# A gated-scan and quantised-product kernel on Trainium2: opening in fours and closing slots of their own

## The chip, the core and the metric

One core of one Trainium2 chip runs the whole kernel. The metric is the device time of one launch in microseconds; before the change it is the median of three runs. The engines are named as in the profile: PE is TensorE, DVE VectorE, ACT ScalarE, POOL GpSimd, SP the engine that issues most DMAs.

## What is computed

x is (2, 8192, 512) in float32, the weights 512x512. From the reference, with the sub-functions' code put in one row:

```python
a = layernorm(x)
z = sigmoid(a @ W_z + b_z)              # W_z: W_zf and W_zs side by side, W_h likewise
h = scan(h[t] = (1 - z[t]) * h[t-1] + z[t] * (a @ W_h + b_h)[t])
y = sigmoid(h @ W_g + b_g) * h
x = x + layernorm(y)
t = layernorm(x) @ hadamard(512)
scale = clip(max(abs(t), axis=-1), 1e-05) / 7
q = clip(round(t / scale), -8, 7) * scale
out = x + layernorm(q @ ternary(weight).T)
```

## The kernel before

The tokens are cut in 128 tiles of 128 (numbered k), four to a chunk; chunks of the two batch rows alternate, so tiles 0 to 3 are of the one and 4 to 7 of the other. The first half of the work has channels on the partitions: a chunk's x is normalised, split in an f16 high and low half (`x_hi`, `x_lo`), transposed by DMA (`x_transposed`) and lies as xT; slot s then computes one block of 128 channels for the whole chunk. A product of such halves (`three`) is 12 matmuls of 128x512: z in bank Z, h in bank H, the gate in bank G. ScalarE makes the sigmoids, VectorE the scan, the low half of the state and `gated` (y). In the second half a tile is 128 tokens: y is transposed on TensorE to bank Y, `batch` and GpSimd's `rstds` give the layer norms' factors for all four norms at once (columns x, y, t, ffn), `t_sum` makes x + norm(y), `norm_t` its norm, GpSimd's butterflies and a 128-block product the Hadamard transform, then `levels_max`, `levels_scale`, `levels_inverse` (VectorE), `levels` (ScalarE, adds a magic number that rounds), `levels_narrowed` (GpSimd, to bf16), `levels_transposed` (DMA, to qT), `ffn` (TensorE, bank F; then VectorE multiplies by the weights' scales and sums), `ffn_spread`, `norm_ffn` (ScalarE, ffn_normed), `last_sum`. The last 10 tiles (`wide`) are transposed by TensorE and use the whole 512x512 Hadamard matrix instead of butterflies.

Each engine runs `slot(s, j)` for s = −5 to 141, all of them in one order written out by hand; a stage of tile k stands in slot k minus its offset (z, h: 0; gate −4; y's transpose −8; t −9; Hadamard −12; ffn −13; its norm −14). Slots 24 to 119 are a loop of eight slots to a pass, the rest is unrolled. Slots from −5 to 7 also hold, in `ahead(s)`, the preparation: the column sums of the squared weights (`norm`, squares by ScalarE), powers of two that scale each column (`powers`, `scale`), the high and low halves of the weights (`hi_half`, `lo_half`), the inverse scales by column (`column`). All engines wait by semaphores only. A bank of PSUM is used again when the last reader of its tile is done: so ffn of tile k waits for `fn_ready` of tile k − 1, y's transpose for `t_ready` of tile k − 1.

## Time and profile before

| | us |
|---|---|
| median of three runs | 1338.23 (1338.2 to 1339.14) |
| the profiled run | 1340.56 |
| its span on the core | 1338.6 |
| TensorE busy | 1251.0 (93%) |
| VectorE, GpSimd, ScalarE busy | 1148.6, 1042.3, 1038.7 |

The span runs from the first to the last instruction of the profiled run. Busy is the time in which an engine has a piece of work; a busy matmul engine may still run at its lower clock.

### The profile page before, as it was taken

How to read it: one execution, taken by the hardware profiler on the slowest of the kernel's cores; microseconds unless marked ns; L12 is line 12 of the kernel's file. 1: busy time of each engine (PE TensorE's matmuls, PEld its weight loads, DVE VectorE, ACT ScalarE, POOL GpSimd, SP SyncE). 2: the span in 40 equal slices, each digit the busy share in tenths (PEclk: the TensorE clock that was granted, in tenths of full speed). 3: DMA queues.
4: the chain of work that ended last, by engine and by line, in shares of the span. 5: the costliest groups of instructions: out<-in, count | busy, mean ns of one | idle time of the engine just before them, and what ended most of it. 6: DMA issues, size and time to landing. Idle time of an engine off the chain costs nothing. (4 is left out here: it accounts for less than half of the span.)

```text
span 1338.6 us, 27055 instructions
## 1 busy us (share of the span) xinstructions
PE 1251.0 (93%) x6621; PEld 633.8 (47%) x6741; DVE 1148.6 (86%) x2655; ACT 1038.7 (78%) x1822; POOL 1042.3 (78%) x2166
## 2 busy tenths in 40 slices
PE   1789999999999999999999999999999999999853
PEld 0335554555555555555555555554545454545431
DVE  4686899999999999999999999999999999887763
ACT  4445888888888888888888888888888888887763
POOL 2313788888888888888888888888888888888664
PEclk9989999999999999999999999999999999999997
DMA  7622345655544455555544555555445554443221
GB/s 214 166 63 63 73 94 136 121 139 119 140 117 107 119 138 119 136 121 134 122 109 117 131 125 130 127 128 129 114 109 125 129 125 98 94 107 64 68 62 57
DMA packets 368410, 153.51 MB, mean 115 GB/s; under 512 B 332124, under 2 KB 334568, under 8 KB 368360
## 3 DMA queue, kind: packets, MB, share of 16 engines
q1 hardware_dynamic: 364736, 148.43, 47.9%
q10 hardware_dynamic: 3624, 4.53, 1.1%
q8 instruction: 17, 0.28, 0.1%
q14 instruction: 33, 0.27, 0.1%
HBM read 38.08 MB, written 33.55 MB: 54 GB/s over the span
## 5 line engine op out<-in xcount | busy, mean ns | idle before, releaser
L951 PE MATMUL bankZ<-xT,wz_hi 128*128 128x512 f16 x1024 | 308.1, 383 | 19.7 <-DMA xT<-x_split 19.7
L951 PE MATMUL bankH<-xT,wh_hi 128*128 128x512 f16 x1024 | 304.6, 379 | 0.0
L518 ACT ACTIVATE bankG<-bankG,raw_biases,inverse_scales 128x512 f32<-128x512 f32 x128 | 96.2, 752 | 149.6 <-PE bankG L951 149.6
L951 PE MATMUL bankG<-h_hi,wg_hi 128*128 128x512 f16 x512 | 194.6, 380 | 3.6 <-DVE h_lo L758 2.6
L951 PE MATMUL bankZ<-xT,wz_lo 128*128 128x512 f16 x512 | 195.6, 382 | 0.0
L951 PE MATMUL bankG<-h_lo,wg_hi 128*128 128x512 f16 x512 | 194.8, 380 | 0.0
L951 PE MATMUL bankG<-h_hi,wg_lo 128*128 128x512 f16 x512 | 194.8, 380 | 0.0
L951 PE MATMUL bankH<-xT,wh_lo 128*128 128x512 f16 x512 | 194.0, 379 | 0.0
L424 POOL TENSOR_SCALAR q<-q_plus_magic 128x512 bf16<-128x512 f32 x128 | 191.7, 1498 | 0.0
L559 ACT ACTIVATE q_plus_magic<-bankK,magic,q_inverse 128x512 f32<-128x512 f32 x128 | 99.6, 778 | 74.8 <-DVE q_inverse L817 74.8
L951 PEld LDWEIGHTS bankH<-xT,wh_hi 128*128 128x128 f16 x1024 | 100.3, 98 | 121.1 <-issue 0.5
L843 DVE TENSOR_TENSOR_SCAN h_scaled<-one_minus_z,h_scaled,bankH 128x512 f32<-128x512 f32 x120 | 152.2, 1268 | 0.6
L389 POOL TENSOR_TENSOR rsqrt<-var_eps,minus_half 128x4 f32<-128x4 f32 (+2 forms) x147 | 140.3, 954 | 11.5
L951 PEld LDWEIGHTS bankZ<-xT,wz_hi 128*128 128x128 f16 x1024 | 100.7, 98 | 101.7 <-issue 17.3
L767 DVE SCALAR_TENSOR_TENSOR bankF<-bankF,w_row 128x512 f32<-128x512 f32 x128 | 89.4, 698 | 61.6 <-PE bankF L967 61.6
L967 PE MATMUL bankF<-ternary,qT 128*128 128x512 bf16 x393 | 108.6, 387 | 34.7 <-ACT ffn_normed L593 28.2
L806 DVE TENSOR_REDUCE absmax<-bankK 128x1 f32<-128x512 f32 x128 | 88.5, 692 | 32.8 <-PE bankK L1021 17.3
L836 DVE SCALAR_TENSOR_TENSOR bankH<-bankH,h_bias,z 128x512 f32<-128x512 f32 x128 | 96.0, 750 | 17.7 <-PE bankH L951 17.5
L387 POOL TENSOR_TENSOR var_eps<-mean_var,eps 128x4 f32<-128x4 f32 (+2 forms) x147 | 29.6, 201 | 104.3 <-DVE mean_var L801 82.1
L545 ACT ACTIVATE z<-bankZ,z_bias,z_scale 128x512 f32<-128x512 f32 x128 | 99.5, 777 | 12.2 <-PE bankZ L951 12.2
L568 ACT ACTIVATE tn<-x_ring,minus_mean_rstd,rstd 128x512 f32 (+1 forms) x128 | 103.8, 811 | 0.4 <-POOL minus_mean_rstd L398 0.4
L593 ACT ACTIVATE ffn_normed<-bankF,minus_mean_rstd,rstd 128x512 f32<-128x512 f32 x128 | 98.6, 771 | 5.7 <-POOL minus_mean_rstd L398 4.9
(148 smaller groups left out, 3014.8 us busy)
## 6 DMA issues: line engine op xcount, KB each, us to landing
x_ring<-in_x SPq DMA_DIRECT2D x32, 1024.0 KB, 5.8
out_dram<-x_ring SPq DMA_DIRECT2D x128, 256.0 KB, 2.2
xT<-x_split SPq DMA_TRANSPOSE x128, 3.2
qT<-q SPq DMA_TRANSPOSE x128, 2.4
tT<-t_split SPq DMA_TRANSPOSE x118, 3.1
raw_g<-in_W_g ACTq DMA_DIRECT2D x1, 1024.0 KB, 10.7
x_ring<-in_weight ACTq DMA_DIRECT2D x1, 1024.0 KB, 7.2
y<-in_W_zf ACTq DMA_DIRECT2D x1, 512.0 KB, 6.9
```

The source lines that it names most:

```text
L389: gp.tensor_tensor(rt[:, cols_], ve[:, cols_], mhalf[:, cols_], ALU.pow).then_inc(pool, 1)
L424: gp.tensor_scalar(q16[:, :], qv[:, :], MAGIC, None, ALU.subtract).then_inc(q_ready, 1)
L518: nc.scalar.activation(pG[:, :], pG[:, :], ACT.Sigmoid, bias=raw_b[:, 2, b:b + 1], scale=inv[:, 2, b:b + 1]).then_inc(gate_ready, 1)
L545: nc.scalar.activation(z_sb[:, :], pZ[:, :], ACT.Sigmoid, bias=z_bias[:, 0, b:b + 1], scale=z_scale[:, 0, b:b + 1]).then_inc(z_ready, 1)
L559: nc.scalar.activation(qv[:, :], pK[:, :], ACT.Identity, bias=magic[:, 0:1], scale=qi[:, kj:kj + 1]).then_inc(qv_ready, 1)
L568: nc.scalar.activation(tn[:, :], x_tile(k), ACT.Identity, bias=nb[:, bj, 2:3], scale=rs[:, bj, 2:3]).then_inc(tn_ready, 1)
L593: nc.scalar.activation(fn[:, :], pF[:, :], ACT.Identity, bias=nb[:, bj, 3:4], scale=rs[:, bj, 3:4]).then_inc(fn_ready, 1)
L767: v.scalar_tensor_tensor(pF[:, :], pF[:, :], 1.0, w_row[:, :], ALU.mult, ALU.mult, accum_out=y_sum[:, 1, :]).then_inc(f_ready, 1)
L836: v.scalar_tensor_tensor(pH[:, :], pH[:, :], h_bias[:, b:b + 1], z_sb[:, :], ALU.add, ALU.mult).then_inc(zh_ready, 1)
L843: v.tensor_tensor_scan(hs[:, c, b, :], a_sb[:, :], pH[:, :], 0.0 if first else hs[:, c, b, D - 1:D], ALU.mult, ALU.add).then_inc(h_ready, 1)
L951: last = nc.tensor.matmul(ps[:, :], *operands[n], start=n == 0, stop=n == 3 * NB - 1)
L967: last = nc.tensor.matmul(pF[:, :], qT[:, p, b * P:(b + 1) * P], tern[:, b, :], start=b == 0, stop=b == NB - 1)
```

## The change

*The opening.* Slots now start at 0. In front of them each engine has an `opening()`. SP loads x chunk 0, the two halves of W_z and of W_h (which ScalarE's queue loaded), and chunk 1, and then transposes tiles 0 to 3, which do not wait for one another; W_g's load follows. VectorE takes bn_stats of four tiles, GpSimd computes their factors in one chain of four columns (`first_rstds`), ScalarE normalises into banks A, K, G, A, and the halves lie in four places (`x_halves`). The squares of W_z are made in four blocks on ScalarE, those of W_h on GpSimd, and the halves and scales of the weights go by blocks, too. Tiles 4 and 5 are normalised, split and transposed at the end of slot 1, tiles 6 and 7 at the end of slot 2 (`first_tiles`). g's squares take the row scale as they are made in slot 1; its scaling is one pass in slot 3, its high half in slot 4.

*The closing.* Slots from 128 on, one more than before, use a `tail()` with an order of its own on each engine but SP. ffn alternates between banks Z and F (`f_bank`), and y between H and Y (`y_bank`), for the tiles that come in these slots, so that each waits for tile k − 2. For the ten wide tiles the levels stay in float32 with bits set such that their upper half is the bf16 number (`level_bits`); TensorE transposes them to bank T and ScalarE copies and shifts them into qT (`levels_copied`), in place of GpSimd's narrowing and the DMA.

The main slots' orders, 8 to 127, are otherwise as they were.

```diff
+LEVEL_BITS = 0x4040
+LEVEL_STEP = 2.0 ** -6
...
+    def first_tiles(s):
+
+        return (2 * s + 2, 2 * s + 3) if isinstance(s, int) and 1 <= s <= NB // 2 else ()
...
+        def f_bank(k):
+            return pZ if f_tail(k) and (k - N - FF) % 2 == 0 else pF
...
+        def y_bank(k):
+            return pH if y_tail(k) and (k - N - YT) % 2 == 0 else pY
...
+            return (pA, pK, pG, pA, pA, pK, pA, pK)[k] if opened(k) else pA
...
-            for s in range(LOOP1, LAST + 1):
-                slot(s, s % BODY)
+            for s in range(LOOP1, LAST + 2):
+                (tail if s >= N else slot)(s, s % BODY)
...
                 sp.wait_ge(xs_ready, k + 1)
-                if after(k, 1):
+                if NB <= k < OPEN:
+                    sp.wait_ge(xT_in, NB * 16)
+                elif k >= OPEN:
                     sp.wait_ge(xT_in, k * 16)
...
+            def opening():
+                load(0, 0)
+                halves(raw_z, W_zf, W_zs, got_z)
+                halves(raw_h, W_hf, W_hs, got_h)
+                load(0, 1)
+                for k in range(NB):
+                    x_transposed(k, k)
+                sp.dma_start(raw_g[:, :, :], W_g.rearrange("(k p) n -> p k n", p=P)).then_inc(got_g, 16)
+                sp.wait_ge(x_in[0], 16)
+                load(1, 0)
...
+            def opening():
+                first_rstds(0)
+                gp.wait_ge(got_h, 32)
+                for b in range(NB):
+                    gp.tensor_tensor(sq_h[:, b, :], raw_h[:, b, :], raw_h[:, b, :], ALU.mult).then_inc(squares_h, 1)
+                first_rstds(1)
...
+            def tail(s, j):
+                if s == N:
+                    t_mean(s + TM, j + TM - LT)
+                if active(s + TB) and not wide(s + TB):
+                    butterfly_1(s + TB)
+                    butterfly_2(s + TB)
+                if active(s + FA):
+                    ffn_mean(s + FA, j + FA - LF)
+                if in_batch(s):
+                    ffn_eps(s, j)
+                    rstds(s, j)
+                if active(s + TM + 1):
+                    t_mean(s + TM + 1, j + TM + 1 - LT)
+                if active(s + QC) and not wide(s + QC):
+                    levels_narrowed(s + QC)
...
+            def levels_copied(k):
+                act.wait_ge(qv_ps, k - WIDE + 1)
+                act.wait_ge(f_ps, k - 1)
+                nc.scalar.activation(qT[:, k % 2, :], pT16, ACT.Copy, scale=1.0 / LEVEL_STEP,
+                                     bias=-3.0 / LEVEL_STEP).then_inc(qT_ready, 1)
...
+            def opening():
+                act.wait_ge(got_z, 32)
+                for b in range(NB):
+                    nc.scalar.activation(sq_z[:, b, :], raw_z[:, b, :], ACT.Square).then_inc(squares, 1)
+                for k in range(NB):
+                    norm_x(k, k, None, None)
+                    x_hi(k, k)
+                hi_half(0, raw_z, wz_hi)
...
+            def opening():
+                for k in range(NB):
+                    first_stats(k)
+                first_batch(0)
+                ve_.wait_ge(got_brow, 32)
+                link(v.scalar_tensor_tensor(b_row[:, :], b_row[:, :], 2.0, b_row[:, :], ALU.mult, ALU.mult))
+                link(v.tensor_scalar(b_row[:, :], b_row[:, :], TINY, None, ALU.max))
+                ve_.wait_ge(norms, 1)
+                powers(0, rows[:, 0, :], pZ[:, :])
+                for b in range(NB):
+                    if b % 2 == 0:
+                        x_lo(b // 2, b // 2)
+                    scale_block(0, b, raw_z, rows[:, 0, :])
+                for k in (2, 3):
+                    x_lo(k, k)
+                lo_half(0, raw_z, wz_hi, wz_lo)
+                ve_.wait_ge(norms, 2)
+                link(v.scalar_tensor_tensor(rows[:, 1, :], pH[:, :], 2.0 * D, b_row[:, :], ALU.mult, ALU.add))
+                powers(1, rows[:, 1, :], rows[:, 1, :])
+                for b in range(NB):
+                    scale_block(1, b, raw_h, rows[:, 1, :])
+                z_columns()
+                lo_half(1, raw_h, wh_hi, wh_lo)
+                h_columns()
...
+                    if f_tail(k):
+                        pe.wait_ge(a_ready, N)
+                        pe.wait_ge(fn_ready, k - 1)
+                    elif after(k, 1):
                         pe.wait_ge(fn_ready, k)
...
+                if s > N:
+                    ffn(s + FF - 1, (j + FF - 1) % 2)
+                    y_transposed(s + YT - 1, (j + YT - 1) % BODY)
+                hadamard_product(s, j)
+                gate_product(s, j, slice(0, 4))
+                t_transposed(s, j)
+                levels_transposed(s + HD - 1)
+                gate_product(s, j, slice(4, 3 * NB))
```

ScalarE in the opening, before the change (L468 squares, L527 and L586 the norm and high half of x, L472 high halves of the weights):

```order
L468 ACTIVATE h_lo<-y 128x2048 [waits got_z]
L527 ACTIVATE bankA<-x_ring,minus_mean_rstd,rstd 128x512 [waits nb_ready]
L586 ACTIVATE x_split<-bankA 128x512 [waits xn_ready]
L468 ACTIVATE h_lo<-y 128x2048 [waits got_h]
L472 ACTIVATE wz_hi<-y 128x2048 [waits scaled]
L527 ACTIVATE bankK<-x_ring,minus_mean_rstd,rstd 128x512 [waits nb_ready]
L586 ACTIVATE x_split<-bankK 128x512 [waits xn_ready]
L472 ACTIVATE wh_hi<-y 128x2048 [waits scaled]
L527 ACTIVATE bankA<-x_ring,minus_mean_rstd,rstd 128x512 [waits xs_ready,nb_ready]
L586 ACTIVATE x_split<-bankA 128x512 [waits xT_in,xn_ready]
```

And with the change (L744 squares, L626 and L689 norm and high half, L570 weights):

```order
L744 ACTIVATE h_lo<-y 128x512 [waits got_z]
L744 ACTIVATE h_lo<-y 128x512 x3
L626 ACTIVATE bankA<-x_ring,first_minus_mean_rstd,first_rstd 128x512 [waits nb_open]
L689 ACTIVATE x_split<-bankA 128x512 [waits xn_ready]
L626 ACTIVATE bankK<-x_ring,first_minus_mean_rstd,first_rstd 128x512 [waits nb_open]
L689 ACTIVATE x_split<-bankK 128x512 [waits xn_ready]
L626 ACTIVATE bankG<-x_ring,first_minus_mean_rstd,first_rstd 128x512 [waits nb_open]
L689 ACTIVATE t_split<-bankG 128x512 [waits xn_ready]
L626 ACTIVATE bankA<-x_ring,first_minus_mean_rstd,first_rstd 128x512 [waits xs_ready,nb_open]
L689 ACTIVATE tT<-bankA 128x512 [waits xn_ready]
L570 ACTIVATE wz_hi<-y 128x512 [waits scaled] x4
L570 ACTIVATE wh_hi<-y 128x512 [waits scaled] x4
```

The four tiles now stand in a row ahead of all high halves, with the squares of W_z alone before them.

ScalarE in a closing slot without a gate, before (L574 `t_spread`, L579 `ffn_spread`, L534 `t_hi`, L559 `levels`, L593 `norm_ffn`, L568 `norm_t`):

```order
L574 ACTIVATE squares_out,mean_var<-x_ring,mean_var 128x512 [waits mean_t,t_ready]
L579 ACTIVATE squares_out,mean_var<-bankF,mean_var 128x512 [waits mean_f]
L534 ACTIVATE tT<-bankA 128x512 [waits had_ps,tT_ps]
L559 ACTIVATE q_plus_magic<-bankK,magic,q_inverse 128x512 [waits q_ready,qi_ready]
L593 ACTIVATE ffn_normed<-bankF,minus_mean_rstd,rstd 128x512 [waits out_ready,nb_ready]
L568 ACTIVATE tn<-x_ring,minus_mean_rstd,rstd 128x512 [waits tT_ps,nb_ready]
```

And with the change (L669 `norm_t`, L675, L680 the spreads, L702 `norm_ffn`, L695 `levels_copied`, L633 `t_hi`, L660 `levels`):

```order
L669 ACTIVATE tn<-x_ring,minus_mean_rstd,rstd 128x512 [waits tT_ps,nb_ready]
L675 ACTIVATE squares_out,mean_var<-x_ring,mean_var 128x512 [waits mean_t,t_ready]
L680 ACTIVATE squares_out,mean_var<-bankZ,mean_var 128x512 [waits mean_f]
L702 ACTIVATE ffn_normed<-bankF,minus_mean_rstd,rstd 128x512 [waits out_ready,nb_ready]
L695 ACTIVATE qT<-bankT 128x512 [waits f_ps,qv_ps]
L633 ACTIVATE tT<-bankA 128x512 [waits had_ps,tT_ps]
L660 ACTIVATE q_plus_magic<-bankK,magic_bits,q_inverse 128x512 [waits qv_ps,qi_ready]
```

norm_ffn moved ahead of the levels, behind the spread of a newer tile, and the levels' copy came in.

VectorE in the same kind of slot, before (L763 `last_sum`, L767 `ffn`, L773 `y_stats`, L799 and L801 `batch`, L806 to L817 the levels' scale, L786 `t_lo`, L822 `t_sum`):

```order
L763 TENSOR_TENSOR x_ring<-x_ring,ffn_normed 128x512 [waits fn_ready]
L767 SCALAR_TENSOR_TENSOR bankF,y_sums<-bankF,w_row 128x512 [waits f_ps]
L773 BN_STATS bn_stats<-bankY 128x6 [waits mv_ready,yT_ps]
L799 MEMSET carrier 128x1 [waits nb_ready,stat_y]
L801 BN_AGGR mean_var<-bn_stats 128x2
L806 TENSOR_REDUCE absmax<-bankK 128x1 [waits had_ps]
L812 TENSOR_SCALAR q_scale<-absmax 128x1 [waits amax_ready]
L817 RECIPROCAL q_inverse<-q_scale 128x1 [waits qs_ready]
L786 TENSOR_TENSOR tT<-bankA,tT 128x512 [waits tT_hi_ready]
L822 SCALAR_TENSOR_TENSOR x_ring,y_sums<-bankY,rstd,x_ring 128x512 [waits rs_ready]
```

And with the change (L989 `t_sum`, L932 `ffn`, L938 `y_stats`, L966 and L968 `batch`, L973 to L984 the levels' scale, L926 `last_sum`, L951 `t_lo`):

```order
L989 SCALAR_TENSOR_TENSOR x_ring,y_sums<-bankH,rstd,x_ring 128x512 [waits rs_ready]
L932 SCALAR_TENSOR_TENSOR bankF,y_sums<-bankF,w_row 128x512 [waits mean_f,f_ps]
L938 BN_STATS bn_stats<-bankY 128x6 [waits mv_ready,yT_ps]
L966 MEMSET carrier 128x1 [waits mv_ready,nb_ready,stat_y]
L968 BN_AGGR mean_var<-bn_stats 128x2
L973 TENSOR_REDUCE absmax<-bankK 128x1 [waits had_ps]
L979 TENSOR_SCALAR q_scale<-absmax 128x1 [waits amax_ready]
L926 TENSOR_TENSOR x_ring<-x_ring,ffn_normed 128x512 [waits fn_ready]
L984 RECIPROCAL q_inverse<-q_scale 128x1 [waits qs_ready]
L951 TENSOR_TENSOR tT<-bankA,tT 128x512 [waits tT_hi_ready]
```

t_sum stands first, last_sum between the scale and its inverse, and banks H and Z have come in beside Y and F.

## Rows read from the trace of the kernel before

**Rows 1.** Busy time by stretch: from:to, length, busy (instructions) by engine, PEclk, DMA share, GB/s.
```profile
600.00:700.00 100.00, 99.42 (x533) 50.51 (x543) 91.61 (x211) 82.57 (x146) 86.27 (x170) 1.00 0.51 118
0.00:65.90 65.90, 30.55 (x120) 13.24 (x121) 38.37 (x109) 26.43 (x30) 18.56 (x74) 1.00 0.69 193
1243.00:1338.60 95.60, 55.49 (x269) 28.30 (x271) 55.23 (x145) 53.92 (x101) 53.88 (x159) 0.86 0.22 59
```

**Rows 2.** Instructions in order of time, TensorE, opening: start, length, engine, line, [idle before].
```profile
41.46 1.01 PE L951 MATMUL bankZ<-xT,wz_hi 128*128 128x512 f16 x2 [13.61 <-DMA xT<-x_split]
...
46.28 0.59 PE L951 MATMUL bankH<-xT,wh_hi 128*128 128x512 f16 x2
...
51.46 0.59 PE L951 MATMUL bankH<-xT,wh_hi 128*128 128x512 f16 x2
...
71.94 1.03 PE L951 MATMUL bankZ<-xT,wz_hi 128*128 128x512 f16 x2 [6.07 <-DMA xT<-x_split]
```

**Rows 3.** The same view, the other engines, opening.
```profile
7.42 0.69 DVE L831 BATCH_NORM_STATS2 bn_stats<-x_ring 128x6 f32<-128x512 f32 x1
...
18.09 2.50 DVE L674 TENSOR_TENSOR y<-y,scale_rows 128x512 f32<-128x512 f32 x4
...
20.62 1.91 ACT L472 ACTIVATE wz_hi<-y 128x2048 f16<-128x2048 f32 x1 [6.40 <-DVE y L674]
...
31.07 0.76 ACT L527 ACTIVATE bankA<-x_ring,minus_mean_rstd,rstd 128x512 f32<-128x512 f32 x1
...
32.35 0.78 ACT L527 ACTIVATE bankK<-x_ring,minus_mean_rstd,rstd 128x512 f32<-128x512 f32 x1
...
37.76 2.28 DVE L680 TENSOR_TENSOR wh_lo<-y,wh_hi 128x2048 f16<-128x2048 f32 x1
...
37.77 2.33 POOL L398 TENSOR_TENSOR minus_mean_rstd<-minus_mean_rstd 128x1 f32<-128x1 f32 x1
```

**Rows 4.** The transposes of x, by their source line, all 128.
```profile
L289 SPq DMA_TRANSPOSE xT<-x_split x128: 1232/1232/4589, 13.2 to 1199.6; - x128
...
DMA to landing us min/median/max: 3.1/3.2/9.0
```

**Rows 5.** Instructions in order of time, TensorE, closing.
```profile
1246.65 0.39 PE L951 MATMUL bankG<-h_hi,wg_hi 128*128 128x512 f16 x1 [2.58 <-DVE h_lo L758]
...
1270.08 0.81 PE L967 MATMUL bankF<-ternary,qT 128*128 128x512 bf16 x3 [0.36 <-ACT ffn_normed L593]
...
1316.64 1.02 PE L967 MATMUL bankF<-ternary,qT 128*128 128x512 bf16 x4 [2.74 <-ACT ffn_normed L593]
...
1328.92 1.87 PE L967 MATMUL bankF<-ternary,qT 128*128 128x512 bf16 x4 [4.76 <-ACT ffn_normed L593]
```

**Rows 6.** The same, other engines, one closing slot with no gate.
```profile
1277.29 0.70 DVE L767 SCALAR_TENSOR_TENSOR bankF<-bankF,w_row 128x512 f32<-128x512 f32 x1 [0.48 <-PE bankF L967]
...
1278.35 0.69 ACT L579 ACTIVATE squares_out<-bankF,mean_var 128x512 bf16<-128x512 f32 x1
...
1279.03 0.59 ACT L534 ACTIVATE tT<-bankA 128x512 f16<-128x512 f32 x1
...
1279.36 0.19 POOL L387 TENSOR_TENSOR var_eps<-mean_var,eps 128x3 f32<-128x3 f32 x1 [1.04 <-ACT squares_out L579]
...
1280.89 0.67 DVE L786 TENSOR_TENSOR tT<-bankA,tT 128x512 f16<-128x512 f32 x1
...
1281.01 0.78 ACT L559 ACTIVATE q_plus_magic<-bankK,magic,q_inverse 128x512 f32<-128x512 f32 x1 [1.39 <-DVE q_inverse L817]
...
1281.48 0.74 DVE L822 SCALAR_TENSOR_TENSOR x_ring<-bankY,rstd,x_ring 128x512 f32<-128x512 f32 x1
...
1281.68 0.77 ACT L593 ACTIVATE ffn_normed<-bankF,minus_mean_rstd,rstd 128x512 f32<-128x512 f32 x1
```

**Rows 7.** The same, GpSimd and VectorE, a closing slot with the gate.
```profile
1256.29 1.50 POOL L424 TENSOR_SCALAR q<-q_plus_magic 128x512 bf16<-128x512 f32 x1
...
1257.03 0.69 DVE L763 TENSOR_TENSOR x_ring<-x_ring,ffn_normed 128x512 f32<-128x512 f32 x1 [0.62 <-ACT ffn_normed L593]
```

421 lines of the change are left out of this document (260 added, 161 removed).

## The prediction

> **What bounds the kernel now.** I read the busy time by stretch first, then each engine's instructions in order of time where the stretches differ. In the loop TensorE is busy 99.42 of 100 us, VectorE 91.61, GpSimd 86.27, ScalarE 82.57 [rows 1]: there the matmuls are the bound, and the orders of the loop's slots are untouched by the change. So what can be won lies at the two ends. In the first 65.9 us TensorE works 30.55, in the last 95.6 us it works 55.49 at a mean granted clock of 0.86 [rows 1]. What holds the first matmul is the landing of a transpose of x (13.61 us idle at 41.46), and again at tile 4 (6.07 us idle at 71.94) [rows 2]. In the closing slots every ffn product waits 2.74 us for ScalarE's ffn_normed [rows 5]: nothing is busy there, it is a chain round the engines.
>
> The trace's span is 1338.6 us and the profiled run took 1340.56 us; the median of the three runs is 1338.23. So I take span and median as the same number and subtract from 1338.2.
>
> **The opening, part by part.** Before, tile by tile: statistics, GpSimd's chain, norm, halves, transposes one behind another, all woven between the weights. Before, z of tile 0 starts at 41.46, h at 46.28, z of tile 4 at 71.94 [rows 2].
> *x of tiles 0 to 3.* x lands at 7.42, where the first bn_stats starts; the step from one bn_stats to the next is taken as that of one of the four scaling products, 2.50/4 = .62 [rows 3]. Four and their aggregates: 7.4 + 4 x .62 + .4 = 10.3. GpSimd's chain for four columns: in the closing the one for three starts at 1279.36 and ScalarE's norm, which needs it, at 1281.68 [rows 6], so at most 2.3; I take 2.1, and add .7 for a wait behind a product of VectorE, as seen at 37.77 (below): 13.1. ScalarE's norm and hi half of a tile take 32.35 − 31.07 = 1.28 [rows 3]; four make 5.2: 18.3. VectorE's lo half of tile 3 ends 1.0 later (issue and .69), 19.4, and a transpose lands 3.2 after its issue (median of 128) [rows 4]: **22.6**.
> *Weights.* They are loaded by SP now, ahead of nothing but x; the squares of z (four blocks) lie on ScalarE before its norms, inside the 10.3 to 13.1 in which it waits. The hi halves of z follow the norms: the whole 1.91 [rows 3] in four, 18.3 + 2.0 = 20.3; VectorE's lo halves take 2.28 / 4 = .57 each [rows 3], the last ends at about 21.8 with the x work ahead of it. Both are before 22.6, so z of tile 0 starts at **22.6** and ends 5.1 later with the first part at the low clock (the first chunk's z took 46.28 − 41.46 = 4.8 with doubled matmuls, 1.01 per pair where later pairs take .59 [rows 2]). Weights of h: row powers 1.6 (three passes of .69, .43 and .43, bounded by .69 each, 2.1), four products 2.50, columns .6, lo halves 2.28: 21.8 + 7.0 = **28.8**. So h of tile 0 starts at 28.8 where it stood at 46.28: 17.5 gained. These are all instructions that existed before; only their order and their cut into blocks is new.
> *Slots 0 to 3.* TensorE needs 51.46 − 46.28 = 5.18 a slot [rows 2]; 28.8 + 3 x 5.18 + 2.6 for the last h + 1.3 for the norm and column of g = 48.2. Tiles 4 and 5 are normalised behind slot 1, 6 and 7 behind slot 2, and only when they are in does z of tile 4 begin. Slot 2 ends on VectorE's scan at about 28.8 + 3 x 5.2 = 44.2, then two tiles (norm 1.28 each, lo .69) and 3.2: 49.7. So z of tile 4 starts at about **49.7**, with 1.5 us idle where 6.07 stood. Gain 71.94 − 49.7 = **22.2**. From there the eight-slot rhythm is the old one, TensorE-bound; I charge nothing for slots 4 and 5, where one scaling pass of g (.62 x 4) has moved to slot 3 and the hi half of g to slot 4, up to +1.
> *Bounds.* The best: the stall at tile 4 goes, and h is ready 2 earlier, 26. The worst without a rival: each transpose costs the longest row, 4.59 us of issue or 9.0 to landing [rows 4], of which part is hidden behind the weights of h: 15.
>
> **GpSimd's squares.** The squares of W_h moved from ScalarE (1.91 for 128x2048) to four products on GpSimd. The trace has no such product. Bounds: .2 (its products of a few columns [rows 6]) and 1.50, the quantiser's narrowing of 128x512 [rows 7]; I take 1.2, as it reads twice. From 13.1 that ends at 18, well before VectorE wants the norm at 21.8.
> A 128x1 product of GpSimd that normally takes .19 took 2.33 when it started at 37.77, .01 after a VectorE difference of two operands that lie in SBUF (37.76, 2.28) [rows 3]. So such an operation of VectorE holds GpSimd. The reverse would be VectorE's scaling products standing behind GpSimd's squares. The Trainium skill (SBUF — State Buffer, Who interferes with whom) has it both ways: VectorE with two SBUF inputs contends with a GpSimd instruction that reads SBUF. By that rule the trace agrees for VectorE first; for GpSimd first I looked at the narrowing at 1256.29 (1.50 long), under which VectorE's x_ring sum of two SBUF operands began at 1257.03 and took its usual .69 [rows 7], and it does not agree. I go by the rows; the rule is the second rival.
>
> **The closing.** Three stretches.
> *Slots 128 to 131* (gate 124 at 1246.65 to ffn(118) at 1270.08 [rows 5], 23.4 us). They keep the gate's twelve matmuls, and state_lo is now ahead of the batch. The 2.58 us idle before the gate shrinks by the .7 of one VectorE pass; .3 more in each of three slots from ffn no longer waiting on its bank: **1.6**.
> *Seven plain slots* (1270.08 to 1316.64 [rows 5]), 46.56 or 6.65 each, among them one at the low clock. The chain now is ffn, its mean, spread, rstd chain, ffn_normed, next ffn: all on the one bank F. With F and Z taking turns that chain may last two slots and no longer decides. What is next? The longest ring that is left goes over the orders on ScalarE and VectorE: t_sum to t_spread 1.06 (as ffn 1277.29 to its spread 1278.35 [rows 6]), t_spread .68, ffn_spread .68 (1278.35 to 1279.03), norm_ffn .67 (1281.01 to 1281.68), the copy of levels .5, t_hi .64, t_lo .59 (1280.89 to 1281.48), back to t_sum: 4.8, with an issue or two **4.9**. ScalarE's own work is 4.4, TensorE's 3.8 to 4.2. So 7 x 4.9 = 34.3: **12.3** gained. Dropped with it: GpSimd's narrowing, 1.50, and the transpose by DMA, for four TensorE transposes (.6, no row is for bf16; the f32 ones take .60) and one ScalarE copy (.59 as L534 [rows 6]). For tiles 118 to 127 ScalarE gains a pass it did not have; it has the room.
> *The last two tiles.* From ffn(125) at 1316.64 to the end, 22.0. That is two rounds of ffn, 1328.92 − 1316.64 = 12.3 [rows 5], 1.9 for the last product at the low clock, and 7.8 for its scaling, spread, rstd, norm, sum and store, whose instructions stay as they are. Only the two rounds shrink, to 3.95 each on the mean (4.9 for ffn(126); the last two tiles have no newer tile between them on ScalarE): 12.3 − 7.9 = **4.4** gained.
> *Sum* 1.6 + 12.3 + 4.4 = 18.3. Bounds: 8 (slots stay near 5.9 and the last tiles win half) and 23 (slots at ScalarE's 4.4, last tiles 6).
>
> **Sum.** 22.2 + 18.3 = 40.5; 1338.2 − 40.5 = **1297.7**, say 1297.5.
>
> **Rivals.**
> 1. *The transposes land late.* All four are issued without waiting for each other, with 2 MB of x and 3 MB of weights still going; the first transpose of the trace issued 4.59 and one landed after 9.0 [rows 4]. Then z(0) starts at 18.4 + .7 + 4.6 + 7 = 30.7, h(0) at 35.5, 6.7 later than summed: **1304**. For: the DMA share of the first stretch is .69 against .51 in the loop [rows 1]. Against: the loads are issued earlier than the transposes by 10 us.
> 2. *GpSimd's squares hold VectorE.* Four of 1.2, of which three fall on scaling products of z or h: 3 to 4 us on the weights of h: **1301**. Against: [rows 7]. This is where the skill's rule, named above, would lead.
> 3. *The closing stays a ring of 5.6 to 6.4 a slot*, because the levels' new path (max, scale, levels, TensorE, copy) needs ScalarE twice in one slot: 7 x .7 to 1.5 = 5 to 10 less: **1303 to 1308**; and the clock falls for long idle stretches of TensorE (0.86 now), making more of TensorE's 4.
> 4. *Slower.* The loop starts with its engines in another phase: norms, t path and ffn lie otherwise around the four matmul groups. If a loop slot of 9.5 us lengthens by .4 us over 104 slots, that eats the 40.5. VectorE's 91.61 of 100 [rows 1] leaves .8 a slot; the price would be 41 and more: **1340 to 1350**. Against: the orders of the loop's slots are the same, and the eight slots from 16 to 23 run unrolled in the same order ahead of it.
> 5. *The change doesn't do what it says*: a wait such as `xs_ready` on bank A for tile 3 or `a_ready` for the tail binds it again. That gives half of either gain: in 1 to 3.
>
> **How the numbers follow.** Sums as made, 1292 to 1302: .60, with rival 2 within. Rival 1, about 1304: .12. Rival 3, 1303 to 1308: .14. 1 and 3 together, 1311 and above: .03. Better than 1292 (both upper bounds): .07. Slower: .03. About .01 is left for no change. The range holds 8 of 10 and more if it reaches from 1289 (upper bounds of the one end, middle of the other) to 1308. A measurement of this kernel tells .2%, 2.7 us, from no change: faster .96, same .01, slower .03.
>
> **What would show it.** Right: in the changed trace z of tile 0 at 22 to 24 and h at 28 to 30, z of tile 4 at 49 to 51 with under 3 us idle; the closing's ffn products 4.9 apart with ScalarE as what the others wait for, not ffn_normed alone; the loop's slots at 9.5 and TensorE 99 of 100. Wrong: z of tile 0 behind a transpose at 30 (rival 1); scaling products of VectorE above .8 while GpSimd squares (2); ffn products 6 apart (3); TensorE under 98 of 100 in 600 to 700 (4).

## The result and the profile after

| | before | changed |
|---|---|---|
| median of four runs | 1338.68 us (1338.2 to 1339.56) | 1309.09 us (1308.04 to 1310.4) |
| ratio, 95% interval | | 0.9775 (0.9763 to 0.9788) |
| profiled run, its span | 1340.56, 1338.6 | 1308.88, 1307.0 |
| TensorE busy in the span | 1251.0 (93%) | 1248.8 (96%) |
| mean granted clock | 0.988 | 0.996 |

The change gained 2.25%, 29.6 us; 40.5 were forecast, and 1309.1 lies just outside the range that ended at 1308. In the spans it is 31.6 us. The page of the changed kernel (busy tenths in 40 slices, the clock, and the queue by which an engine's instructions come: packets, MB, share):

```profile
PE   3999999999999999999999999999999999999885
...
PEclk9999999999999999999999999999999999999998
...
q14 instruction: 88, 0.72, 0.2%
```

The same queue in the kernel before:

```profile
q14 instruction: 33, 0.27, 0.1%
```

TensorE is full from the second slice on, and it is idle only at the ends. But the instruction queue moved 88 packets where it moved 33, the first sign of something that the forecast had not looked at. In the middle of the loop the busy shares answer to [rows 1]: TensorE fell from 99.42 to 99.20.

```profile
600.00:700.00 100.00, 99.20 (x537) 50.22 (x546) 89.24 (x207) 81.82 (x145) 84.17 (x167) 1.00 0.53 124
```

**The opening.** TensorE in order of time, answering to [rows 2]: z of tile 0 at 29.08 (41.46 before), h at 33.72 (46.28), z of tile 4 at 55.28 (71.94) with 1.78 us idle where 6.07 stood.

```profile
28.17 1.12 PE L1092 MATMUL bankY<-ident,scale_rows 128*128 128x128 f32 x4 [5.67 <-DVE scale_rows L813]
...
29.08 1.06 PE L1128 MATMUL bankZ<-xT,wz_hi 128*128 128x512 f16 x2
...
33.72 0.59 PE L1128 MATMUL bankH<-xT,wh_hi 128*128 128x512 f16 x2
...
55.28 0.60 PE L1128 MATMUL bankZ<-xT,wz_hi 128*128 128x512 f16 x2 [1.78 <-DMA xT<-tT]
```

The other engines there, in order of time: x in and the statistics, GpSimd's power, the first pass of z's powers, the scaling of z.

```profile
9.08 2.47 DVE L831 BATCH_NORM_STATS2 first_stats<-x_ring 128x6 f32<-128x512 f32 x4 [7.10 <-DMA x_ring<-in_x]
...
12.68 1.21 POOL L432 TENSOR_TENSOR first_rsqrt<-first_var_eps,minus_half 128x4 f32<-128x4 f32 x1
...
16.66 0.69 DVE L811 TENSOR_SCALAR scale_rows<-bankZ 128x512 int32<-128x512 int32 x1 [3.66 <-PE bankZ L1085]
...
18.57 2.37 DVE L818 TENSOR_TENSOR y<-y,scale_rows 128x512 f32<-128x512 f32 x2
```

x came in 1.7 us later than in [rows 3], z's powers could begin only at 16.66, and a pair of scaling products, 1.25 by [rows 3], took 2.37. The last transpose of tiles 0 to 3 was issued at 24.89 and landed at 28.06. Ahead of z on TensorE's queue stood the column of W_h's scales (the first line above), which held it for another 1.0; h began as soon as z had ended and W_h's low halves were there (33.6).

**The loop.** ScalarE's gate sigmoids mark the tiles. Before, those of tiles 24, 119 and 123:

```profile
300.21 0.75 ACT L518 ACTIVATE bankG<-bankG,raw_biases,inverse_scales 128x512 f32<-128x512 f32 x1 [1.04 <-PE bankG L951]
...
1204.29 0.75 ACT L518 ACTIVATE bankG<-bankG,raw_biases,inverse_scales 128x512 f32<-128x512 f32 x1 [1.04 <-PE bankG L951]
...
1242.36 0.75 ACT L518 ACTIVATE bankG<-bankG,raw_biases,inverse_scales 128x512 f32<-128x512 f32 x1 [1.40 <-PE bankG L951]
```

Changed, the same three:

```profile
281.73 0.75 ACT L610 ACTIVATE bankG<-bankG,raw_biases,inverse_scales 128x512 f32<-128x512 f32 x1 [1.04 <-PE bankG L1128]
...
1189.27 0.75 ACT L610 ACTIVATE bankG<-bankG,raw_biases,inverse_scales 128x512 f32<-128x512 f32 x1 [1.04 <-PE bankG L1128]
...
1227.34 0.75 ACT L610 ACTIVATE bankG<-bankG,raw_biases,inverse_scales 128x512 f32<-128x512 f32 x1 [1.40 <-PE bankG L1128]
```

From gate 24 to gate 119 the kernel before takes 904.1 us, the changed one 907.5: 3.5 us were lost in a loop whose orders are the same. A pass of eight slots takes 76.13 before; in the changed kernel, of the twelve stretches of eight slots from gate 24 on, the first eleven take 76.23 to 76.57, 76.45 on the mean. They are those that hold a jump back to the loop's head; the twelfth, behind the last jump, takes 76.13. VectorE in the first slot of a pass of the changed kernel shows it ("issue" is idle time in which nothing that the profile shows was waited for):

```profile
694.55 0.70 DVE L932 SCALAR_TENSOR_TENSOR bankF<-bankF,w_row 128x512 f32<-128x512 f32 x1 [1.55 <-issue]
...
696.79 0.18 DVE L968 BATCH_NORM_AGGREGATE mean_var<-bn_stats 128x2 f32<-128x6 f32 x1 [0.51 <-issue]
...
698.79 0.68 DVE L921 SCALAR_TENSOR_TENSOR h_lo<-h_scaled,h_hi 128x512 f16<-128x512 f32 x1
```

The same instruction as the first of these in the kernel before, in the same pass:

```profile
710.29 0.70 DVE L767 SCALAR_TENSOR_TENSOR bankF<-bankF,w_row 128x512 f32<-128x512 f32 x1 [0.42 <-PE bankF L967]
```

And TensorE in the same slot of the changed kernel, at the gate product:

```profile
699.60 0.39 PE L1128 MATMUL bankG<-h_hi,wg_hi 128*128 128x512 f16 x1 [0.16 <-DVE h_lo L921]
```

VectorE is idle 1.55 us at the head of its pass, where .42 stand before, loses .51 more a moment later, and the low half of the state (L921) comes late for one gate product in each pass: that slot takes 9.84 us on TensorE on the mean, the seven others 9.52 as before. It happens behind each of the eleven jumps.

**The closing.** From gate 123 to the end: 1338.6 − 1242.4 = 96.2 before, 1307.0 − 1227.3 = 79.7 after, 16.6 gained. TensorE's ffn products of tiles 116, 117, 118, 119, 120, 125 and 127, answering to [rows 5]:

```profile
1241.20 0.81 PE L1159 MATMUL bankF<-ternary,qT 128*128 128x512 bf16 x3 [1.98 <-DMA qT<-q]
...
1248.64 1.04 PE L1159 MATMUL bankZ<-ternary,qT 128*128 128x512 bf16 x4 [1.44 <-DMA qT<-q]
...
1255.14 0.81 PE L1159 MATMUL bankF<-ternary,qT 128*128 128x512 bf16 x3
...
1259.46 1.04 PE L1159 MATMUL bankZ<-ternary,qT 128*128 128x512 bf16 x4 [0.69 <-ACT qT L695]
...
1264.34 1.04 PE L1159 MATMUL bankF<-ternary,qT 128*128 128x512 bf16 x3 [1.02 <-ACT qT L695]
...
1288.34 1.04 PE L1159 MATMUL bankZ<-ternary,qT 128*128 128x512 bf16 x4 [0.69 <-ACT qT L695]
...
1296.59 1.89 PE L1159 MATMUL bankZ<-ternary,qT 128*128 128x512 bf16 x4 [2.27 <-ACT qT L695]
```

The two first wait for the levels' DMA, which they did not before. From 119 on three slots in a row are 4.88 us where 6.37, 6.74 and 7.40 stood; from 118 to 125 it is 33.2 where 46.6 stood. What they wait for is now ScalarE's copy of the levels.

### The profile page after: what moved, and what is told of

Read it like the earlier page. It is cut to its first block, busy times and chain, and to the rows that moved or that the text cites. A ratio compares the mean times of both kernels' runs of the same rounds, so it can differ in the third digit from the quotient of the medians.

```text
span 1307.0 us, 27070 instructions
## 1 busy us (share of the span) xinstructions
PE 1248.8 (96%) x6660; PEld 633.1 (48%) x6781; DVE 1142.0 (87%) x2649; ACT 1043.4 (80%) x1846; POOL 1013.0 (78%) x2096
## 4 chain that ended last, share of the span: by engine, by line
PE 84%; DVE 7%; issue 5%; DMA 1%; ACT 1%; POOL 1%; DVEq 0%; SPq 0%; POOLq 0%; ACTq 0%
PE bankG L1128 24%; PE bankZ L1128 23%; PE bankH L1128 22%; PE bankF L1159 7%; PE bankY L1173 4%; PE bankK L1215 2%; PE bankK L1214 2%; DVE h_scaled L1010 1%; DVE absmax L973 1%; DMA y<-in_W_zs 1%; DVE h_lo L921 1%; DVE x_split L1017 1%; DVE bankH L1003 1%; DVE bn_stats L938 0%; DMA qT<-q 0%
## 5 line engine op out<-in xcount | busy, mean ns | idle before, releaser
L610 ACT ACTIVATE bankG<-bankG,raw_biases,inverse_scales 128x512 f32<-128x512 f32 x128 | 96.1, 751 | 132.2 <-PE bankG L1128 132.2
L517 POOL TENSOR_SCALAR q<-q_plus_magic 128x512 bf16<-128x512 f32 x118 | 176.7, 1497 | 0.1
L660 ACT ACTIVATE q_plus_magic<-bankK,magic,q_inverse 128x512 f32<-128x512 f32 x118 | 91.8, 778 | 68.0 <-DVE q_inverse L984 68.0
L482 POOL TENSOR_TENSOR rsqrt<-var_eps,minus_half 128x4 f32<-128x4 f32 (+3 forms) x139 | 135.6, 975 | 11.0
L932 DVE SCALAR_TENSOR_TENSOR bankF<-bankF,w_row 128x512 f32<-128x512 f32 x121 | 84.4, 697 | 55.9 <-PE bankF L1159 44.8
L1159 PE MATMUL bankF<-ternary,qT 128*128 128x512 bf16 x365 | 98.7, 379 | 12.3 <-ACT qT L695 4.1
L973 DVE TENSOR_REDUCE absmax<-bankK 128x1 f32<-128x512 f32 x128 | 88.2, 689 | 24.1 <-PE bankK L1215 20.7
L669 ACT ACTIVATE tn<-x_ring,minus_mean_rstd,rstd 128x512 f32 (+1 forms) x128 | 104.0, 812 | 0.6 <-POOL minus_mean_rstd L491 0.4
L1003 DVE SCALAR_TENSOR_TENSOR bankH<-bankH,h_bias,z 128x512 f32<-128x512 f32 x128 | 96.1, 751 | 8.4 <-PE bankH L1128 8.2
L650 ACT ACTIVATE one_minus_z<-bankZ,z_bias,z_scale 128x512 f32<-128x512 f32 x128 | 99.2, 775 | 0.0
L702 ACT ACTIVATE ffn_normed<-bankF,minus_mean_rstd,rstd 128x512 f32<-128x512 f32 x121 | 93.2, 771 | 2.3
```

The lines of the kernel that those rows point to most:

```text
L482: gp.tensor_tensor(rt[:, cols_], ve[:, cols_], mhalf[:, cols_], ALU.pow).then_inc(pool, 1)
L517: gp.tensor_scalar(q16[:, :], qv[:, :], MAGIC, None, ALU.subtract).then_inc(q_ready, 1)
L610: nc.scalar.activation(pG[:, :], pG[:, :], ACT.Sigmoid, bias=raw_b[:, 2, b:b + 1], scale=inv[:, 2, b:b + 1]).then_inc(gate_ready, 1)
L650: nc.scalar.activation(a_sb[:, :], pZ[:, :], ACT.Sigmoid, bias=z_bias[:, 1, b:b + 1], scale=z_scale[:, 1, b:b + 1]).then_inc(a_ready, 1)
L669: nc.scalar.activation(tn[:, :], x_tile(k), ACT.Identity, bias=nb[:, bj, 2:3], scale=rs[:, bj, 2:3]).then_inc(tn_ready, 1)
L702: nc.scalar.activation(fn[:, :], f_bank(k)[:, :], ACT.Identity, bias=nb[:, bj, 3:4], scale=rs[:, bj, 3:4]).then_inc(fn_ready, 1)
```

## The experiments

All changes are against the changed kernel but where it is said otherwise. Times are medians; because the kernel before took 1339.6 to 1340.3 beside them and 1338.7 beside the changed kernel, the ratios are what compares.

### Where VectorE's loop begins

The Trainium skill (Runtime: NRT & Kernel Launch, Instruction fetch mechanics) says that an engine's sequencer holds two blocks of 256 instructions, fetched in order, and that a taken branch to an instruction outside of them waits until its block is fetched. By that, an estimate: VectorE's pass has 267 instructions in the changed program, so it lies in two blocks or in three, as it begins behind a border or just ahead of one. The new opening has 26 instructions fewer on VectorE ahead of the loop (541 against 567). Three runs test it; a wait that is met at once serves as an instruction that does nothing.

```diff
             v.memset(ones, 1.0).then_inc(consts, 1)
             ve_.wait_ge(consts, 2)
+            for _ in range(48):
+                ve_.wait_ge(consts, 2)
```

Two such waits make one instruction, so these are 24.

> The changed kernel with 24 more instructions on VectorE, all of them satisfied waits in its first microseconds, when it has nothing to do. Theory (instruction fetch): the changed program put VectorE's loop start just ahead of a border of the blocks in which instructions are fetched, so each of the 12 loop passes fetches anew (88 packets on the instruction queue against 33); 24 instructions move it past the border. Then the first slot of a pass has no 1.55 us of issue idle on VectorE, a pass takes 76.1 us instead of 76.5, and the time falls by 12 x .33 = 3.5 to 4 us, to about 1305.3. Rival (the engines' phase, set by the new opening, makes VectorE late once a pass): nothing changes, 1309.

Measured: 1306.37 us, ratio 0.9749 (0.9736 to 0.9762). The instruction queue of this kernel, and the same two gates, 24 and 119:

```profile
q14 instruction: 33, 0.27, 0.1%
```

```profile
282.26 0.75 ACT L610 ACTIVATE bankG<-bankG,raw_biases,inverse_scales 128x512 f32<-128x512 f32 x1 [1.05 <-PE bankG L1130]
...
1186.34 0.75 ACT L610 ACTIVATE bankG<-bankG,raw_biases,inverse_scales 128x512 f32<-128x512 f32 x1 [1.04 <-PE bankG L1130]
```

904.1 us, as before the change, every pass 76.13, and the packets are 33 again. No issue idle over .13 us is left on VectorE in the loop, and 24 instructions that do nothing give 3.5 us back. The span fell by only 1.7, because the opening was .5 longer and the closing 1.2: a product of ffn there took 1.89 us where .81 to 1.04 are usual, at the lower of the two clocks, behind a wait of 2.60 for the levels' DMA.

With `range(12)`, 6 instructions:

> The same with only 6 more instructions. The idle of the changed kernel stands before instruction 1 and instruction 10 of the pass, so the border should lie some 10 behind the head: with 6 more the head is still ahead of it. Fetch theory: passes of 76.5 us and the issue idle stay, time as the changed kernel's, 1309. Rival that any added instruction shakes the phase: passes change as with 24.

Measured: 1320.16 (one run), 11 us over the number expected. The stall stayed, as the fetch theory had it, but it grew: the eleven passes with a jump take 77.3 to 77.7 us, 1.3 over those of before, not .3, and 14.7 us in the loop. The waits of VectorE from 300 to 1140 us (total, times, longest):

```profile
DVE bn_stats L940 <- issue: 17.6, 11, 1.7
...
DVE bankF L934 <- issue: 13.4, 9, 1.6
```

That is two stalls of about 1.55 us a pass, the second at the very next piece of VectorE's work. In the changed kernel the second one is .51 and comes only after 1.7 us of work (694.55 to 696.28). That fits a border that lies some way behind the head there, so that the work covers a part of the second fetch, and close behind it with 6 more instructions, where the second fetch is seen almost in full; no view shows the border itself. The rival, that any added instruction shakes the engines' phase, would have it that 6 and 24 do alike; they do the opposite.

The third run adds it to the kernel before, where the loop starts behind the border:

```diff
+            for _ in range(200):
+                ve_.wait_ge(consts, 2)
...
             def ahead(s):
+                if -2 <= s < 10:
+                    for _ in range(22):
+                        ve_.wait_ge(consts, 2)
```

> The kernel before with 232 more instructions on VectorE ahead of its loop (satisfied waits, 100 at the start and 11 in each of the slots -2 to 9). By the fetch theory this puts its loop's head a few instructions ahead of the next border: passes of 76.5 us instead of 76.14, issue idle of about 1.5 us before the first scaled ffn of a pass, some 50 packets more on the instruction queue, and about 4 us more in all, 1342 and what the opening loses by the waits. Rival (the stall belongs to the new opening's phase): passes stay at 76.14.

Measured: 1348.09 (one run). Its instruction queue, and VectorE's wait of the same name:

```profile
q14 instruction: 89, 0.73, 0.2%
```

```profile
DVE bankF L772 <- issue: 10.6, 7, 1.6
```

Packets and stall appear in the kernel before, whose opening and closing nothing else had touched: eleven passes of 76.6 on the mean, 5.5 us in the loop. The waits themselves cost .6 at the first gate, and the closing is 1.6 longer, which I did not follow up; with that the time is 6 us over the 1342 expected. The new opening's phase is not needed for the stall. So the loss in the loop was instruction fetch, and the traces agree with the Trainium skill's rule named above, at a price of .3 to 1.3 us a jump.

### SP's place for the stores

Ahead of the late levels in the changed kernel, VectorE's `last_sum` and SP's queue of DMAs, then GpSimd's wait:

```profile
1233.64 1.50 POOL L517 TENSOR_SCALAR q<-q_plus_magic 128x512 bf16<-128x512 f32 x1
...
1237.35 0.68 DVE L926 TENSOR_TENSOR x_ring<-x_ring,ffn_normed 128x512 f32<-128x512 f32 x1
...
1238.06 0.34 SPq L320 DMA_DIRECT2D out_dram<-x_ring  x1
...
1238.50 1.22 SPq L365 DMA_TRANSPOSE qT<-q  x1
...
1241.06 0.20 POOL L516 TENSOR_TENSOR carrier<-magic 128x1 f32<-128x1 f32 x1 [1.27 <-DMA qT<-q]
```

The narrowing of tile 116 had ended at 1235.1, and its transpose was issued at 1238.50, 3.4 us later: SP stood at the store of tile 114, whose last_sum now comes a slot later on VectorE. The run:

```diff
-                k = s + OUT
-                if active(k):
+                k = s + OUT - (s > N)
+                if active(k) and s != N:
                     store(k)
...
-            for s in range(FIRST, LAST + 1):
+            for s in range(FIRST, LAST + 2):
                 slot(s)
```

> The changed kernel with SP's stores in slots from 129 on moved one slot later, as VectorE's last_sum was. Theory: in the changed kernel the store of tile s-14 stands on SP's queue ahead of the levels' transpose of the next slot and waits for a last_sum that now comes a slot later; ffn(116) and ffn(117) then wait 1.98 and 1.44 us for qT. Moved, these two waits go: 3.4 us off if nothing else is late there, 2 at least; about 1306.5. Rival (the DMA path of the levels, narrowing 1.50 and 2.4 to landing, is itself too long for the new slots): the waits stay, 1309.

Measured: 1305.84 us, ratio 0.9741 (0.9728 to 0.9754); from gate 123 to the end 76.5 us against 79.7. The ffn products of tiles 116 to 118:

```profile
1239.35 1.04 PE L1159 MATMUL bankF<-ternary,qT 128*128 128x512 bf16 x4 [0.26 <-DMA qT<-q]
...
1245.41 1.03 PE L1159 MATMUL bankZ<-ternary,qT 128*128 128x512 bf16 x4
...
1251.69 1.03 PE L1159 MATMUL bankF<-ternary,qT 128*128 128x512 bf16 x4
```

The waits of 1.98 and 1.44 are .26 and none, and the slots 6.1 and 6.1 where they were 7.8 and 7.4. The closing had lost 3.1 us because every engine had been reordered but SP.

### TensorE or the DMA for the last ten levels

On top of the run store, levels of tiles 118 to 127 by GpSimd and DMA:

```diff
-                if active(s + QD) and not wide(s + QD):
+                if active(s + QD):
...
-                if active(s + QC) and not wide(s + QC):
+                if active(s + QC):
...
-                levels_transposed(s + HD - 1)
...
```

> The changed kernel with SP's stores a slot later (as in the run named store) and the last ten tiles' levels by GpSimd's narrowing and the DMA transpose, as before, in place of TensorE and ScalarE's copy; the closing's orders and alternating banks as changed. Theory: the alternating banks and the new orders bring the gain and the levels' path has a whole slot of cover: closing slots of 4.9 to 5.2 us, within 3 us of the run store. Rival: narrowing 1.50 and 2.4 to 2.6 to landing become the ring: slots of 5.5 and more, 5 us over it.

Measured: 1312.37 us, ratio 0.9789 (0.9771 to 0.9807), 6.5 us over the run store; gate 123 to the end is 83.7 us. TensorE's waits in the closing:

```profile
PE bankF L1152 <- DMA qT<-q: 9.1, 4, 2.7
PE bankZ L1152 <- DMA qT<-q: 8.9, 4, 4.0
```

My expectation was wrong and the rival right: I had taken narrowing and transpose to be covered by a whole slot, but TensorE waits 18.0 us for them, and the five slots from tile 119 on are 5.3 to 5.9. So the alternating banks and the new orders, with the stores in place, are worth 12.5 us of the closing by themselves (96.2 to 83.7), and TensorE's transposes 7.2 more (83.7 to 76.5).

### The old closing behind the new opening

```diff
-                (tail if s >= N else slot)(s, s % BODY)
+                slot(s, s % BODY)
```

and with it the single banks and the levels by DMA.

> The changed kernel's opening with the closing of the kernel before (its orders, single banks, levels by GpSimd and DMA). The two profiles put the closing's share at 96.2 - 79.7 = 16.6 us (from the sigmoid of gate 123 to the end): expected 1309.1 + 16.6 = 1325.7, its closing slots 6.37 apart. If the parts helped or hindered each other it comes out elsewhere.

Measured: 1326.92 us, ratio 0.9901 (0.988 to 0.9921); gate 123 to the end 96.1 us, before 96.2. The parts add up: 1.2 us over the expectation, of which 1.1 stand at the first gate already (64.92 for 63.79). There z of tile 4 ran in part at the lower clock (granted .66 from 55 to 60 us, 1.00 in the changed kernel) and took 4.29 us instead of 2.60; levels_by_dma has the same (.66, 4.29, first gate at 65.21). So one and the same opening can come out at either. TensorE was idle 1.99 and 2.02 us ahead of it in these two and up to 2.47 in others where the clock did not fall, so the idle time alone does not decide it, and what does stays open. What is left, 1%, is the opening's gain less the loop's loss.

### What the opening waits for

W_z came in at 13.70, where ScalarE had it at 9.21 before. Its loads were put back on ScalarE's queue:

```diff
         def _(act):
+            for n, w in enumerate((W_zf, W_zs)):
+                act.dma_start(raw_z[:, :, n * D // 2:(n + 1) * D // 2],
+                              w.rearrange("(k p) n -> p k n", p=P)).then_inc(got_z, 16)
...
-                halves(raw_z, W_zf, W_zs, got_z)
```

> The changed kernel with the two loads of W_z issued first on ScalarE's queue, as the kernel before did, the rest of the opening as changed. Theory: W_z came in at 13.7 instead of 9.2 because it stood behind x on one queue, and the squares, powers and scales of z and after them the weights of h wait for it; with it at 9.5 the norms of x start at 14.5 instead of 15.8 and h of tile 0 at about 31 instead of 33.7: 2 to 3 us off, 1306.5. Rival (the loads share one bandwidth whatever the queue): W_z at 13 again, 1309.

Measured: 1307.99 us, ratio 0.9759 (0.9746 to 0.9773), no difference from the changed kernel that can be told. ScalarE and VectorE:

```profile
11.03 2.19 ACT L746 ACTIVATE h_lo<-y 128x512 bf16<-128x512 f32 x4 [6.33 <-DMA y<-in_W_zs]
...
14.85 0.69 DVE L865 SCALAR_TENSOR_TENSOR q_plus_magic<-q_plus_magic 128x512 f32<-128x512 f32 x1 [4.53 <-DMA q_plus_magic<-in_b_hs]
...
18.59 2.38 DVE L820 TENSOR_TENSOR y<-y,scale_rows 128x512 f32<-128x512 f32 x2
```

The squares began at 11.03, 2.7 us earlier, and ScalarE's norms at 13.13. But h of tile 0 stayed at 33.78: VectorE stood 4.53 us on b_h, whose load had gone behind W_z's and which is next on its queue. Its powers of z began at 16.93. A wait moved, it did not go. So, on top of this run, VectorE's two passes over b_row were put behind the low halves of z:

```diff
-                ve_.wait_ge(got_brow, 32)
-                link(v.scalar_tensor_tensor(b_row[:, :], b_row[:, :], 2.0, b_row[:, :], ALU.mult, ALU.mult))
-                link(v.tensor_scalar(b_row[:, :], b_row[:, :], TINY, None, ALU.max))
                 ve_.wait_ge(norms, 1)
...
                 lo_half(0, raw_z, wz_hi, wz_lo)
+                ve_.wait_ge(got_brow, 32)
+                link(v.scalar_tensor_tensor(b_row[:, :], b_row[:, :], 2.0, b_row[:, :], ALU.mult, ALU.mult))
+                link(v.tensor_scalar(b_row[:, :], b_row[:, :], TINY, None, ALU.max))
```

> The run wz_on_act once more, with VectorE's two passes over b_row moved from ahead of z's powers to ahead of the norm of W_h. Theory: with W_z in 2.7 us earlier nothing was gained, because VectorE then stood 4.5 us on the load of b_h, the next thing on its queue; with that wait moved, the powers of z start at about 13.9 instead of 16.7 and h of tile 0 at 31 instead of 33.7: 2 to 3 us off the changed kernel, ratio .9755. Rival (x's transposes or the squares of W_h are next and hold h): 33.5, no gain.

Measured: 1308.2 us, ratio 0.9763 (0.9749 to 0.9776). In the trace h of tile 0 is at 32.68, 1.0 earlier, not 2 to 3. The powers did start at 14.10, 2.6 earlier. Of these, 1.2 went to the two passes over b_row themselves: in the changed kernel they are made while VectorE waits for z's norm, and here they stand in the row of work that ends last. Another .6 went to the scaling products, which now lie wholly under GpSimd's squares (and .2 came back from a pass of z's powers that no longer does):

```profile
15.76 2.13 DVE L820 TENSOR_TENSOR y<-y,scale_rows 128x512 f32<-128x512 f32 x2
...
18.41 2.37 DVE L820 TENSOR_TENSOR y<-y,scale_rows 128x512 f32<-128x512 f32 x2
```

Four products took 4.5 us, 3.9 in the changed kernel, where 2.5 is their time in [rows 3]. The next run shows that it is the squares. They went to ScalarE, behind the high halves of z, in the otherwise changed kernel:

```diff
-                gp.wait_ge(got_h, 32)
-                for b in range(NB):
-                    gp.tensor_tensor(sq_h[:, b, :], raw_h[:, b, :], raw_h[:, b, :], ALU.mult).then_inc(squares_h, 1)
...
                 hi_half(0, raw_z, wz_hi)
+                act.wait_ge(got_h, 32)
+                for b in range(NB):
+                    nc.scalar.activation(sq_h[:, b, :], raw_h[:, b, :], ACT.Square).then_inc(squares_h, 1)
```

> The changed kernel with the squares of W_h on ScalarE, behind the high halves of z, not on GpSimd. Theory (GpSimd reading SBUF holds VectorE's two-operand products): the two pairs of scaling products that took 2.37 and 1.52 us take 1.25 each, VectorE is done with z's low halves 1.3 earlier; the squares end at about 26, so h gains at most that: h of tile 0 at 32.7 to 33.9, time 1308 to 1309.5. Rival (no hold): the products still take 2.37 and 1.52.

Measured: 1308.15 us, ratio 0.9763 (0.9745 to 0.9781), not to be told from the changed kernel in the median. The same two pairs of products:

```profile
18.17 1.28 DVE L818 TENSOR_TENSOR y<-y,scale_rows 128x512 f32<-128x512 f32 x2
...
19.97 1.28 DVE L818 TENSOR_TENSOR y<-y,scale_rows 128x512 f32<-128x512 f32 x2
```

1.28 and 1.28, where 2.37 and 1.52 stood; h of tile 0 at 32.97, .75 earlier. VectorE had z's low halves done 1.7 us earlier (24.9 for 26.6), but then waited .92 for W_h's norm, whose squares ScalarE now makes late. So GpSimd's products of two SBUF operands had held VectorE's. By the Trainium skill (SBUF — State Buffer, Who interferes with whom) a VectorE instruction with two SBUF inputs contends with a GpSimd instruction that reads SBUF: these traces agree, and [rows 7], with another operation on GpSimd, does not.

### All four at once

The four edits in one kernel: the 24 instructions of padding, the stores a slot later, W_z on ScalarE's queue with b_row late, and the squares of W_h on ScalarE.

> Four mends of the changed kernel at once: 24 instructions of padding on VectorE (-3.5), SP's stores a slot later in the closing (-3.2), W_z on ScalarE's queue with b_row late (-2.5) and the squares of W_h on ScalarE (-.7). If they are independent the sum is 9.9: 1309.1 - 9.9 = 1299.2, ratio .971. If the closing falls to the lower clock as it did with the padding, 1.2 more. Passes of 76.13, h of tile 0 at 30.5.

Measured: 1299.27 us, ratio 0.9692 (0.9678 to 0.9705), 1299.2 expected: faster than both kernels. Passes of 76.13, 33 packets, and 75.9 us behind gate 123. That the sum was met to .1 is in part luck: against the changed kernel's trace the opening gave 2.4 us to the first gate where 3.2 were expected, and the closing 3.8 for 3.2. The opening:

```profile
25.31 1.12 PE L1096 MATMUL bankY<-ident,scale_rows 128*128 128x128 f32 x4 [1.80 <-DVE scale_rows L817]
...
26.21 1.06 PE L1132 MATMUL bankZ<-xT,wz_hi 128*128 128x512 f16 x2
...
31.34 0.63 PE L1132 MATMUL bankH<-xT,wh_hi 128*128 128x512 f16 x2
```

h of tile 0 is at 31.34, not 30.5. VectorE had the weights of h ready at 30.7; z of tile 0 began only at 26.21, right behind the column of W_h's scales, for which TensorE's queue waited 1.80. The halves of x had been ready at 20.1. That putting z ahead of this column would give the last .6 was not tried.

## Why the prediction was wrong, step by step

The spans compare part by part, gain in us:

| part | forecast | measured |
|---|---|---|
| start to z of tile 4 | 22.2 | 16.7 |
| z of tile 4 to gate 0 | 0 | 1.8 |
| gate 0 to gate 24 | 0 | 0.0 |
| gate 24 to gate 123, the loop | 0 | −3.5 |
| gate 123 to ffn(118) | 1.6 | −0.1 |
| ffn(118) to ffn(125) | 12.3 | 13.4 |
| ffn(125) to the end | 4.4 | 3.3 |
| sum | 40.5 | 31.6 |

- **The base.** From 1297.5 to 1309.1 are 11.6 us. The parts in the table make 8.9 of them. The gain was summed in the span of one profiled run and taken off the median; that the two were the same number before was chance, since a run takes 1.9 us more than its span (1340.56 and 1338.6, 1308.88 and 1307.0). That excess is the same in both kernels and costs nothing, but the profiled run before lay 1.9 above its median and the changed one .2 below, so that 31.6 in the spans are 29.6 in the medians: 2.0. The other .7 are rounding and the median before, 1338.68 of four runs for 1338.23 of three. No step of the mechanism is in these 2.7.
- **The opening, weights** is the step that failed most. The sum has z's low halves done at 21.8 and charges 7.0 from there to h: the 7.0 was right (26.6 to 33.6), the 21.8 was 4.8 early. I put the squares of W_z "inside the 10.3 to 13.1 in which it waits", but I had moved its loads behind x on one queue without charging for it: the squares ran from 13.70 to 15.9, 2.8 late. GpSimd's hold took 1.6 of VectorE's time (1.3 in the two pairs of products, .2 in a pass of z's powers that took .67 for .43). The last .4 lie in VectorE's own row, powers, four scaling products, four low halves of x and four of z, which the sum never added up. With all four edits h comes at 31.3, so 2.5 of the 4.9 stay: .7 since z's low halves end at 22.5, 1.2 for the passes over b_row, which now stand in that row, and .6 of TensorE's queue.
- **The opening, x.** The sum had the fourth transpose in at 22.6, on a path beside the weights. But ScalarE's norms stood behind the squares of W_z and VectorE's low halves among z's powers and products: tile 3's low half was done at 24.2 for 19.4, its transpose landed at 28.06, and the column of W_h's scales then held z until 29.08. z ran for the most part at the lower clock (4.6 us) and ended within .1 of h's low halves, so that earlier low halves of h alone would not have brought h in.
- **Rivals 1 and 2.** Late transposes did not come: each of the four landed 3.0 to 3.2 us after its issue. GpSimd's squares did hold VectorE, with the sign that the prediction gave (scaling products of .92 and 1.52), but 1.6 us and not 3 to 4; without them h gained .75, the rest going to the wait for W_h's norm.
- **Slots 0 to 3** took 21.6 from h(0) to z(4), 20.9 in the sum. There is a slip in it: 44.2 with two norms of 1.28, a low half of .69 and 3.2 is 50.7, not 49.7. Added rightly it is 21.9, right to .3, and the forecast of the gain is 1.0 smaller. What the sum left out is that the shorter stall spares z of tile 4 the lower clock: 2.6 us instead of the 5.0 that it took at 71.94; 1.8 of this are left at gate 0. In two of the ten traces with this opening it was spared in part only (4.3 us).
- **The loop** was put at nothing because its orders were untouched. "What can be won lies at the two ends" and rival 4, "another phase", both looked at orders. The orders were the same, and the place of VectorE's loop in its code was not: 3.5 us. The condition that I gave rival 4, .4 us a slot, was off by ten: it was .3 a pass of eight slots. It is shown from both sides, by padding the changed kernel and the one before.
- **Slots 128 to 131** were forecast by the work in them. The order of SP's DMA queue was left out, and a store waiting for a later last_sum took 3.1 us. With the stores moved (run store) this stretch gains 3.2, twice the 1.6 forecast; that surplus is not accounted for.
- **Seven plain slots**: 4.9 forecast; measured 4.32, three of 4.88, 5.10, 4.65 and 4.49, 4.74 on the mean. The size of the ring over t_sum, the spreads, norm_ffn, the copy and the halves fits the three in the middle, with the copy late as its visible end; no run broke that ring to test it. The gain is 13.4 and not 12.3 because the first slot and the last two are shorter than the ring.
- **The last two tiles** gave 3.3 for 4.4. The two rounds took 8.3 us for 7.9. From the last ffn to the end are 10.4 us, 9.7 before: .2 of it lies ahead of the last norm, and .5 is the last store, which landed 2.5 us after its issue, 2.0 before. The last product ran at the lower clock (1.89 us) as before.

## What to carry to other kernels

When a change alters how many instructions an engine has ahead of a loop, look at the loop's own time pass by pass and at the instruction queue's packets: a body longer than one fetch block may be fetched anew at each jump back by where it begins, and padding cured it here. When slots are reordered, take the DMA-issuing queue along as one more in-order engine. When a piece of work is moved out of an idle stretch, ask whether its new place is in the row that ends last, as the passes over b_row were. And when loads change queues, write down when each arrives before costing what waits for it; a load that comes earlier only helps if the next wait on the same engine's queue comes earlier, too.
